# A three-layer graph network and an attention layer: one load on ScalarE's queue in two row ranges, a scan's constant in PSUM, an earlier pair copy, a weighting in two halves

### What does this kernel compute?

```python
h = relu(layernorm(x))
for i in range(3):
    msg  = relu(h[src] + edge_attr_128)
    h    = h + segment_sum(msg, dst)
    h    = relu(bn(h @ W1[i] + b1[i])); h = bn(h @ W2[i] + b2[i])   # relu unless last
x = x + h
h = relu(layernorm(x))
xp = concat(h[src], edge_attr_64) @ Wp.T + bp        # per edge, 4 heads of 32
e  = sum(xp * attn, per head); ex = exp(e - segment_max(e, dst)[dst])
alpha = ex / segment_sum(ex, dst)[dst]
h  = relu((segment_sum(xp * alpha, dst) + h) @ Wo.T + bo)
x  = x + layernorm(h) * gamma + beta
```

### What was edited?

Five edits. The prologue's nodes are loaded into a view of `zall` (`xin`) rather than of `xden`; `blank`, a constant that lies in `xden`, is therefore set in the prologue instead of at the start of the first layer. The loads of `dedge` leave the sync engine's queue for ScalarE's, ahead of ScalarE's first work, and the 127-row load is issued as 112 and 15 rows. The scan of `slots` takes its constant one from PSUM (`onep`) instead of SBUF. The fourth pair copy of a supergroup comes after quad 7 instead of quad 8. The weighting of the attention layer is two instructions of half the columns, the second of them behind the window additions of the group before, and TensorE waits for each half ahead of its four matmuls.

```diff
+        xin = zall[:, 0:NP].rearrange("p (t d) -> p t d", d=D)
+        onep = nps[:, 3, 2 * P + SW:2 * P + SW + 1]
             def _(sp):
-                        sp.dma_start(xres[0:n, t:t + k, :], v).then_inc(s_x, 16)
+                        sp.dma_start(xin[0:n, t:t + k, :], v).then_inc(s_x, 16)
...
-                sp.dma_start(dedge[0:P - 1, 1:SF + 1],
-                             dst[0:(P - 1) * SF].rearrange("(p f) -> p f", f=SF)).then_inc(s_de, 16)
...
             def _(p):
+                nc.gpsimd.memset(blank[:, :], -1.0).then_inc(s_io, 1)
...
             def _(a):
+                EVEN = (P - 1) // 16 * 16
+                a.wait_ge(s_io, 4)
+                for p0, p1 in ((0, EVEN), (EVEN, P - 1)):
+                    a.dma_start(dedge[p0:p1, 1:SF + 1],
+                                dst[p0 * SF:p1 * SF].rearrange("(p f) -> p f", f=SF)).then_inc(s_de, 16)
...
                 a.wait_ge(s_lnv, 1)
                 nc.scalar.activation(var[:, :], var[:, :], ACT.Sqrt).then_inc(s_lna, 1)
...
                             link.step(nc.vector.tensor_tensor_scan(
-                                cum.rearrange("p s c -> p (s c)"), onec[:, 0:1].to_broadcast([P, NT * SGC]),
+                                cum.rearrange("p s c -> p (s c)"), onep.to_broadcast([P, NT * SGC]),
                                 inblk.rearrange("p s c -> p (s c)"), 0.0, ALU.mult, ALU.add))
...
+                    nc.vector.tensor_copy(onep, onec[:, :])
...
-                            if l == 0 and not end and q in (4, 8):
-                                pairs(m + 1, 1 - par, q // 4 + 1)
+                            if l == 0 and not end and q in (4, 7):
+                                pairs(m + 1, 1 - par, 2 if q == 4 else 3)
...
                 def sum_step(b, m, q):
-                    pe.wait_ge(s_m3[s], n + 1)
+                    pe.wait_ge(s_m3[s], n * 2 + 1)
                     for j in range(J):
+                        if j == J // 2:
+                            pe.wait_ge(s_m3[s], n * 2 + 2)
...
+                    def weighted(half):
+                        lo, hi = half * GE // 2, (half + 1) * GE // 2
+                        nc.vector.tensor_tensor(
+                            msg[:, s, lo:hi].rearrange("p (q d) -> p q d", d=HD),
+                            ring_rows(m, q)[:, lo:hi].rearrange("p (q d) -> p q d", d=HD),
+                            exc[:, m, q * J * H + lo // HD:q * J * H + hi // HD].unsqueeze(2).to_broadcast(
+                                [P, J * H // 2, HD]),
+                            ALU.mult).then_inc(s_m3[s], 1)
+
                     v.wait_ge(s_exc, (b + 1) * 16)
-                    nc.vector.tensor_tensor(
-                        msg[:, s, :].rearrange("p (q d) -> p q d", d=HD),
...
+                    weighted(0)
...
                     elif not start:
                         add_window(b - 1, K - 1)
...
+                    weighted(1)
```

More of the change, by code:

```diff
@@ L386, in _ @@
                     sp.dma_start(bpc[:, :], bproj.unsqueeze(1)).then_inc(s_ld, 16)
-                sp.dma_start(dedge[0:P - 1, 1:SF + 1],
-                             dst[0:(P - 1) * SF].rearrange("(p f) -> p f", f=SF)).then_inc(s_de, 16)
[L390 to L397, removed]
                 sp.wait_ge(s_ld, 16 * LOADS)
                 sp.wait_ge(s_x, 16 * ROWS)
-                sp.wait_ge(s_de, 16 * 5)
+                sp.wait_ge(s_de, 16 * 6)
                 sp.wait_ge(s_cap, 2)
@@ L407, in _ @@
             def _(p):
-                nc.gpsimd.memset(xres[:, NT - 1, :], 0.0).then_inc(s_io, 1)
+                nc.gpsimd.memset(xin[:, NT - 1, :], 0.0).then_inc(s_io, 1)
                 nc.gpsimd.memset(srci[:, (G - 1) * J:G * J], 0).then_inc(s_io, 1)
@@ L446, in _ @@
                 v.wait_ge(s_x, 16 * ROWS)
-                layer_norm(v, link, 0, xres[:, :, :], bN)
+                layer_norm(v, link, 0, xin[:, :, :], bN)
                 assert link.n == LN0 + 1
@@ L470, in _ @@
                 link.step(nc.vector.tensor_reduce(bad[:, 0:1], inside, AX.X, ALU.add))
-                v.wait_ge(s_de, 16 * 5)
+                v.wait_ge(s_de, 16 * 6)
                 link.step(nc.vector.tensor_tensor(cap[:, :], dedge[:, 1:SF + 2], dedge[:, 0:SF + 1], ALU.is_lt))
@@ L499, in _ @@
             def _(a):
+                EVEN = (P - 1) // 16 * 16
[3 more added lines that the diff above has]
+                                dst[p0 * SF:p1 * SF].rearrange("(p f) -> p f", f=SF)).then_inc(s_de, 16)
+                a.dma_start(dedge[P - 1:P, 1:SLAST + 1], dst[(P - 1) * SF:E].unsqueeze(0)).then_inc(s_de, 16)
+                with nc.allow_non_contiguous_dma(reason="one word of each partition"):
+                    a.dma_start(dedge[1:P, 0:1], dst[0:(P - 1) * SF].rearrange("(p f) -> p f", f=SF)
+                                [:, SF - 1:SF]).then_inc(s_de, 16)
+                    a.dma_start(dedge[0:P - 2, SF + 1:SF + 2], dst[SF:(P - 1) * SF].rearrange("(p f) -> p f", f=SF)
+                                [:, 0:1]).then_inc(s_de, 16)
+                    a.dma_start(dedge[P - 2:P - 1, SF + 1:SF + 2],
+                                dst[(P - 1) * SF:(P - 1) * SF + 1].unsqueeze(0)).then_inc(s_de, 16)
                 a.wait_ge(s_lnv, 1)
@@ L739, in _ @@
                 def _(p):
-                    if l == 0:
-                        nc.gpsimd.memset(blank[:, :], -1.0).then_inc(s_io, 1)
                     def scatter(n, nh, par):
@@ L1750, in sum_step @@
                         ALU.is_equal).then_inc(s_h3[s], 1)
-                    v.wait_ge(s_exc, (b + 1) * 16)
-                    nc.vector.tensor_tensor(
-                        msg[:, s, :].rearrange("p (q d) -> p q d", d=HD),
-                        ring_rows(m, q).rearrange("p (q d) -> p q d", d=HD),
-                        exc[:, m, q * J * H:(q + 1) * J * H].unsqueeze(2).to_broadcast([P, J * H, HD]),
-                        ALU.mult).then_inc(s_m3[s], 1)
+                    def weighted(half):
[6 more added lines that the diff above has]
+                            ALU.mult).then_inc(s_m3[s], 1)
+                    v.wait_ge(s_exc, (b + 1) * 16)
+                    weighted(0)
                     if q in (1, 2) and not (isinstance(b, int) and b == B):
```

### What does the profiler show before the change?

How to read it: one execution, slowest core, us unless ns; L and a number is a source line. 1 busy time by engine, 2 the same in 40 slices (tenths; PEclk the granted TensorE clock), 3 DMA queues, 4 the chain that set the end, 5 groups by cost and what they waited for, 6 DMA issues and landing times. The chain is left out here.

```text
span 6807.2 us, 123986 instructions
## 1 busy us (share of the span) xinstructions
PE 5045.9 (74%) x42653; PEld 4595.8 (68%) x42654; DVE 4070.2 (60%) x8514; ACT 1945.1 (29%) x3229; POOL 4407.6 (65%) x4309
## 2 busy tenths in 40 slices
PE   1556556565565679999889999768878888878885
PEld 1555555555555569899789998657777777767775
DVE  5556555565555477777777777744444445444446
ACT  1444444344444443333343333300000000000002
POOL 2677777777777535555345555267777777777771
PEclk6777777777777789999999999867777767776775
DMA  7666666666666367777477777433232333333321
GB/s 160 221 230 217 224 229 224 234 217 229 233 223 229 133 219 271 260 261 266 165 279 261 258 268 268 141 95 81 78 79 78 81 81 82 81 81 81 79 75 46
DMA packets 672628, 1194.13 MB, mean 175 GB/s; under 512 B 215794, under 2 KB 469742, under 8 KB 659138
## 3 DMA queue, kind: packets, MB, share of 16 engines
q1 hardware_dynamic: 444910, 836.66, 35.1%
q0 software_dynamic: 137216, 285.72, 14.7%
q10 hardware_dynamic: 90324, 69.76, 3.2%
HBM read 920.33 MB, written 271.41 MB: 175 GB/s over the span
## 5 line engine op out<-in xcount | busy, mean ns | idle before, releaser
L761 POOL DMA_INDIRECT work<-table,idx x1584 | 1526.2, 964 | 1134.0 <-DVE idx L882 474.0
L1562 POOL DMA_INDIRECT work<-table,idx x1616 | 1682.4, 1041 | 619.7 <-issue 511.0
L1095 PE MATMUL wps<-work 128*128 128x136 f32 x10404 | 1631.0, 303 | 189.4 <-ACT work L953 176.7
L850 DVE TENSOR_TENSOR work<-nps,ring 128x544 f32<-128x544 f32 (+1 forms) x1326 | 941.4, 710 | 1124.3 <-PE wps L1095 1071.5
L1095 PEld LDWEIGHTS wps<-work 128*128 128x128 f32 x10404 | 1400.3, 203 | 259.5 <-ACT work L953 213.6
L751 POOL DMA_INDIRECT slots_d<-xden x1088 | 1181.2, 1086 | 388.6 <-issue 322.0
L953 ACT ACTIVATE work<-work 128x512 f32<-128x512 f32 (+1 forms) x1326 | 822.3, 620 | 1644.1 <-DVE work L854 1571.7
L854 DVE TENSOR_TENSOR work<-nps,ring 128x512 f32<-128x512 f32 (+1 forms) x1326 | 895.6, 675 | 55.1 <-PE nps L1084 53.9
L1646 DVE TENSOR_TENSOR ring<-nps,work 128x1024 f32<-128x1024 f32 x202 | 247.3, 1224 | 980.2 <-DMA work<-table,idx 975.9
L1584 PE MATMUL nps<-we,work 128*128 128x256 f32 x1616 | 675.1, 512 | 136.6 <-ACT work L1783 136.6
L1084 PE MATMUL nps<-zall,xden 128*128 128x128 bf16 (+1 forms) x10404 | 727.3, 219 | 11.5 <-DVE zall L895 11.5
(11 more groups left out here) (258 smaller groups left out, 5481.8 us busy)
## 6 DMA issues: line engine op xcount, KB each, us to landing
ring<-slots_d SPq DMA_DIRECT2D x102, 3315.0 KB, 13.6
work<-in_edge_attr SPq DMA_DIRECT2D x195, 512.0 KB
xden<-in_edge_attr SPq DMA_DIRECT2D x136, 512.0 KB, 4.8
slots_d<-xden SPq DMA_DIRECT2D x68, 994.5 KB
onehot_d<-work ACTq DMA_DIRECT2D x408, 128.0 KB
work<-in_edge_attr SPq DMA_DIRECT2D x201, 256.0 KB, 2.8
work<-table,idx POOLq DMA_INDIRECT x3200
slots_d<-xden SPq DMA_DIRECT2D x68, 663.0 KB
```

Source lines behind the costliest of these rows:

```text
L761: nc.gpsimd.indirect_dma_start(gx[:, s, j * D:(j + 1) * D], None, table, bass.IndirectOffsetOnAxis(ap=idx[:, s, j:j + 1], axis=0),).then_i ...
L850: nc.vector.tensor_tensor(edst[:, i, 0:n, :], iotap.unsqueeze(1).to_broadcast([P, n, SW]), slotted[:, par, q * QT:q * QT + n, D:D + 1].to_ ...
L1095: last = nc.tensor.matmul(wps[par][:, 0:SW], emsg[:, i, t * D:(t + 1) * D], edst[:, i, t, :], start=(q == 0 and t == 0), stop=(q == QUADS ...
L1562: nc.gpsimd.indirect_dma_start(gx[:, s, j * DH:(j + 1) * DH], None, table2, bass.IndirectOffsetOnAxis(ap=idx[:, s, j:j + 1], axis=0)).then ...
```

### How fast was the old version?

| | |
|---|---|
| time, median of three | 6800.7 us |
| the profiled execution: its own time, its span | 6808.96 us, 6807.2 us |
| PE, VectorE (DVE), ScalarE (ACT), GpSimd (POOL) busy | 74%, 60%, 29%, 65% of the span |
| granted TensorE clock, mean | 0.803 |
| 1088 scatters of the first layer (L751) | 1181.2 us busy, mean 1086 ns |
| 1616 gathers of the attention layer (L1562) | 1682.4 us busy, mean 1041 ns |

### What happened to the run time?

The edit saved 2.4% of the run time.

The changed kernel takes 6641.4 us (median of four runs, 6635.4 to 6650.6) against 6799.4 us before on the same chip: a ratio of 0.9764, 95% interval 0.975 to 0.9779. The profiled execution took 6641.5 us with a span of 6639.8 us, 167.4 us shorter than the span before; the execution profiled before was 9.6 us above its median.

The account below looks back on a forecast made before the run. GpSimd's issuing was taken to bound the first layer, and GpSimd hardly to wait in the attention layer; -18 - 80 - 15 - 30 = -143 us gave about 6658 us, range 6605 to 6730.

Parts of the forecast that it names:

- The scan: First layer: with a constant from PSUM the scan no longer stalls GpSimd's scatters, 2.5 us in each of 32 supergroups, -80 us.
- The earlier copy: First layer: ScalarE's copy one quad sooner covers GpSimd's earlier arrival and most of the present wait, some -15 us.
- The prologue: Before the first layer: VectorE's 19.9 us wait for the neighbour list goes, less some 2 us given back, about -18 us.
- some 2 us: Prologue: time given back because the neighbour list's load adds bytes to the first microseconds.
- The halved weighting: Attention layer: two 0.65 us halves stall GpSimd's gathers less over 202 groups, -40 us, of which 30 counted.
- perhaps 0.2 us: Attention layer: forecast drop of GpSimd's stall per group from halving the weighting, over 202 groups -40 us.
- the next limit: Attention layer: the loop through VectorE's index copies may become the limit, so 30 of 40 us were counted.
- with other work between them: Attention layer: condition under which two weighting halves of 0.65 us were to stall the gather less, perhaps 0.2 us a group.
- The way to slower: Scan stalls GpSimd as before; TensorE waits 0.6 us longer in each of 202 groups: 6904 us; slower given 0.03.

### Why the prediction came close, and where its steps were off

The change took the kernel from 6799 to 6641 us; 6658 us was forecast, by four terms. The main cause is that GpSimd, whose issuing of scatters and gathers sets the pace of the first and of the attention layer, is kept out of its work for less time by VectorE. That is shown: with the scan's constant read from SBUF again, and all else as changed, the kernel took 6709 us and the mean scatter rose from 1007 to 1078 ns; with the weighting in one instruction again it took 6683 us and the mean gather rose from 997 to 1033 ns.

*The scan, forecast at -80 us.* The step was that two SBUF operands keep GpSimd out until the scan ends, and that a constant in PSUM frees it. It held: scatters start and end in 0.97 us under a scan that still takes 3.41 us, where one took 3.48 us before, and the scatters' busy time fell by 85 us (1181.2 to 1096.1). The Trainium skill's page "SBUF — State Buffer", section "SBUF: two separate sides", states that a VectorE operation with two SBUF inputs holds a port pair that it shares with GpSimd for the whole instruction, and that the other fully blocks; the trace agrees, with 3.48 us for a scatter under the scan with both inputs in SBUF, and 0.97 us with one of them in PSUM.

*The earlier copy, forecast at -15 us, with the remark that it covers GpSimd's earlier arrival.* The two together came out at -92 us for -95 forecast, from first to last scatter; that the scan's gain needs the earlier copy was foreseen, but adding -80 and -15 hid what each is worth alone. With the constant in PSUM and the copy still after quad 8, the kernel took 6713 us: the scatters were short (1005 ns), and GpSimd waited 120 us for the copy instead of 41 us. From first to last scatter the constant alone gave 20 us of the 92, the copy alone 27 us. Neither is worth much without the other: with the scan's stall gone the chain through quads, copy and scatters takes 2177 us, with the copy moved instead GpSimd's issuing takes 2170 us, so that taking time from one leaves the other.

*The prologue, forecast at -18 us.* VectorE's wait of 19.9 us for the neighbour list went in full. The step that missed is "some 2 us" given back: the nodes, whose loading the list now joins, are ready 5.2 us later (21.3 instead of 16.1 us), so -14.8 us is left. Until then the list's 0.83 MB came on top of the 3.4 MB that the sync engine's queue had moved in either kernel; at the mean 212 GB/s of before that is 3.9 us (an estimate), and the rest goes with a lower mean rate, 200 GB/s. Before, the list's load moved its rows at 25 to 27 GB/s. The Trainium skill's page "DMA: Bandwidth & Descriptors", section "Why a DMA increments its semaphore by 16 and not by 1", says that a load over 127 partitions runs on one of the 16 DMA engines, for want of a common divisor; the trace before agrees, as the packets took 6.4% of 16 engines' time, about a sixteenth, while only that load's rows moved. No run here loaded the 127 rows in one piece from the new queue, so the share of the split is open. An estimate says that the wait needed only the queue: 0.82 MB at 27 GB/s take 30 us, so that a load issued at 2.5 us would land by some 33 us, ahead of the comparison at 70.4 us.

*The halved weighting, forecast at -30 us.* This term was mis-sized. The attention layer took 56.5 us less than in the profile before, but with the weighting whole again, and all else as changed, the kernel took only 42 us more and the layer's gathers 47 us more: 9.5 of the 56.5 us lie between two profiles of the same attention code, the earlier of them of an execution 9.6 us above its median. The stall per group fell by 8 x (1033 - 997) ns = 0.29 us, not by "perhaps 0.2 us", 59 us in all; GpSimd's waits for the index copies, feared as the next limit, took back 11 us (23.6 against 12.5 us), about the 10 us allowed for it. Wrong was also the condition given, two halves "with other work between them": directly behind each other the halves stall GpSimd just as little (996 ns), and the kernel is faster, 6615.6 us. Put behind the window additions, the second half waits with them for TensorE (VectorE waits there 207 us instead of 67 us) while TensorE waits for it. That placement costs some 20 us, by the ratios 0.9764 and 0.9734, and 14.7 us between first and last gather. TensorE's mean granted clock from 4500 to 6450 us was also lower with the halves apart, 0.70 against 0.74; how much of the 20 us is that is not separated.

*The way to slower, at 6904 us.* It had the scan stall GpSimd as before through its other SBUF operands, which the 0.97 us scatters under the scan rule out, and TensorE waiting for the late second half. The latter is real (from 4500 to 6480 us TensorE waited 91 us for a weighting, 45 us in the kernel before), and smaller than feared as long as TensorE may start on the first half: where TensorE was made to wait for both, with the halves apart, the kernel took 6721.7 us, longer than with one whole weighting.

### What carries over to other kernels?

Where GpSimd's indirect DMAs set the pace, look for instructions of it that last longer than the rest, and for the VectorE instruction above them: here putting one operand in PSUM, or cutting an instruction with two SBUF operands in two, freed GpSimd, and the halves needed nothing between them. Don't put a piece of work that another engine waits for behind a wait for that same engine: here that cost some 20 us. When two chains are about equally long, an edit to one of them alone shows little: here 20 and 27 us alone, 92 us together.

### What did the runs show of the hardware?

A constant of one element per partition, read over and over from SBUF, is enough as a scan's second SBUF operand to keep GpSimd out: moving that one column to PSUM took the mean scatter from 1078 to 1007 ns at an all but unchanged scan time (3.42 and 3.41 us). And GpSimd gets in between two VectorE instructions even if the second follows at once: a gather that started 0.17 us into the first of two half weightings took 1.35 us and ended 0.23 us after the second, where one under a whole weighting took 1.89 us and ended 0.82 us after it.
